# Turned-back groups moved in the inversion, passes written out, and identity products added to the scan

**Profiler page.** How to read it: one execution, slowest core, us unless ns; L and a number is a source line. 1 busy time by engine, 2 the same in 40 slices (tenths; PEclk the granted TensorE clock), 3 DMA queues, 4 the chain that set the end, 5 groups by cost and what they waited for, 6 DMA issues and landing times. The chain is left out here.

```text
span 1917.6 us, 69127 instructions
## 1 busy us (share of the span) xinstructions
PE 1589.1 (83%) x26412; PEld 1315.3 (69%) x26413; DVE 1118.4 (58%) x3420; ACT 775.8 (40%) x1805; POOL 746.3 (39%) x944
## 2 busy tenths in 40 slices
PE   5499999999477778577786788877876899999995
PEld 5499999999245565355653557545565799999994
DVE  7546444444267687776767767767765446444442
ACT  2243333333267235672345733456433343333331
POOL 2554422222064551545515454236453124422221
PEclk9999999999679898798888986779977899999998
DMA  9554323222200100001000010000100753432334
GB/s 303 186 166 86 75 50 49 44 50 44 60 5 15 59 22 23 6 11 62 22 23 4 7 68 22 22 2 9 45 18 29 237 137 62 83 66 45 50 50 110
DMA packets 84243, 116.34 MB, mean 61 GB/s; under 512 B 12952, under 2 KB 74464, under 8 KB 82016
## 3 DMA queue, kind: packets, MB, share of 16 engines
q1 hardware_dynamic: 56224, 76.27, 12.8%
q0 software_dynamic: 27360, 37.80, 11.1%
q10 hardware_dynamic: 544, 0.86, 0.1%
HBM read 64.87 MB, written 54.21 MB: 62 GB/s over the span
## 5 line engine op out<-in xcount | busy, mean ns | idle before, releaser
L1059 POOL DMA_INDIRECT x<-ffn_yout,ffn_place x142 | 222.6, 1568 | 531.3 <-DVE ffn_yout L991 459.3
L997 DVE TENSOR_TENSOR ffn_inner<-ffn_inner,ffn_bank 128x512 f32<-128x512 f32 x142 | 97.6, 687 | 349.0 <-PE ffn_bank L871 346.6
L871 PE MATMUL ffn_bank<-ffn_tileT,ffn_gate_now 128*128 128x128 f32 x2272 | 279.8, 277 | 0.0
L871 PE MATMUL ffn_bank<-ffn_tileT,ffn_up_now 128*128 128x128 f32 x2272 | 276.9, 275 | 0.0
L952 ACT ACTIVATE ffn_inner<-ffn_bank 128x512 f32<-128x512 f32 x142 | 84.8, 597 | 458.7 <-PE ffn_bank L871 458.6
L881 PE MATMUL ffn_bank<-ffn_w,ffn_inner 128*128 x1136 | 268.9, 380 | 1.7 <-DVE ffn_yout L991 1.7
L871 PEld LDWEIGHTS ffn_bank<-ffn_tileT,ffn_gate_now 128*128 128x128 f32 x2272 | 268.1, 194 | 0.1
L871 PEld LDWEIGHTS ffn_bank<-ffn_tileT,ffn_up_now 128*128 128x128 f32 x2272 | 265.2, 192 | 0.0
L881 PEld LDWEIGHTS ffn_bank<-ffn_w,ffn_inner 128*128 128x128 f32 x1136 | 205.0, 190 | 24.4 <-issue 2.5
L814 ACT COPY ffn_gate_now<-ffn_w 128x1024 f32 x142 | 148.4, 1045 | 29.5 <-issue 21.9
L814 DVE COPY ffn_up_now<-ffn_w 128x1024 f32 x142 | 98.8, 696 | 52.5 <-issue 41.5
(11 more groups left out here) (550 smaller groups left out, 3152.8 us busy)
## 6 DMA issues: line engine op xcount, KB each, us to landing
ffn_w<-in_w1t_dram SPq DMA_DIRECT2D x16, 1024.0 KB, 5.3
ffn_tile<-xs SPq DMA_DIRECT2D x122, 130.0 KB, 2.1
ffn_w<-in_w2t_dram SPq DMA_DIRECT2D x16, 512.0 KB, 6.5
ffn_x<-in_x_dram SPq DMA_DIRECT2D x16, 256.0 KB, 5.7
x<-ffn_x SPq DMA_DIRECT2D x16, 256.0 KB, 6.0
pass_xa<-x SPq DMA_DIRECT2D x12, 256.0 KB, 3.3
pass_xr<-x SPq DMA_DIRECT2D x12, 256.0 KB, 2.7
x<-pass_xr SPq DMA_DIRECT2D x12, 256.0 KB, 2.2
```

The costliest lines, as they stand in the source:

```text
L871: t = pe.matmul(bank[:, i * P:(i + 1) * P], half_now[half][b][:, k, i * P:(i + 1) * P], rowsT[b][:, k * P:(k + 1) * P], start=(k == 0), st ...
L997: dve.tensor_tensor(inner[b][:, :], inner[b][:, :], p_u[b][:, :], ALU.mult).then_inc(s_act, 1)
L1059: pool.indirect_dma_start(total, bass.IndirectOffsetOnAxis(ap=place[b][:, 0:1], axis=0), yout[b][:, :], None, compute_op=ALU.add).then_inc ...
```

**Starting point.**

| what | value |
|---|---|
| median of 3 runs | 1935.14 us (1928.75 to 1939.04) |
| profiled execution | 1919.41 us, its span 1917.6 us |
| TensorE (PE) busy | 1589.1 us, 83% |
| VectorE (DVE) busy | 1118.4 us, 58% |
| ScalarE (ACT) busy | 775.8 us, 40% |
| GpSimd (POOL) busy | 746.3 us, 39% |

**Task.**

```python
def step(S, inp):
    g, a_t, b_t, k_t, v_t, q_t = inp
    bS = jnp.einsum('bhk,bhkv->bhv', b_t, S)
    S = jnp.exp(g)[..., None] * S + a_t[..., None] * bS[:, :, None, :] + k_t[..., None] * v_t[:, :, None, :]
    o = jnp.einsum('bhk,bhkv->bhv', q_t, S)
    return (S, o)
_, o = jax.lax.scan(step, S0, seq)
...
x = x + 0.5 * _L0_ffn_ref(_layernorm(x, axis=-1), L0_ffn_w1, L0_ffn_w2, L0_ffn_router_w)
x = x + _L0_attn_ref(_layernorm(x, axis=-1), ...)
x = x + 0.5 * _L0_ffn_ref(_layernorm(x, axis=-1), L0_ffn_w1, L0_ffn_w2, L0_ffn_router_w)
```

**Change tried.** The loop over three passes is written out as three bodies. In `invert`, the first product gets a list of terms of its own (terms 1 and 2 are added on VectorE first, so nine sums in place of ten), the second keeps its ten; the eight turn-backs that stood between the first product's sums now stand behind that product (three) or between the second's sums (five), and ScalarE copies their banks in a matching order. In `scan`, TensorE multiplies the identity by a broadcast column of itself into an unused PSUM bank: three times 512 columns as the scan opens, and 128 columns after each step's last products.

```diff
--- before.py
+++ after.py
@@ -1244,8 +1244,8 @@
             between(nc, sb, sem, psum, None, 0, env, {"o": None, "xr": None, **first_rows}, routing, setup)
             clear(nc, sems)
         begin.close()
-        with nc.Fori(0, PASSES - 1) as s:
-            one("pass", s, s + 1)
+        for s in range(PASSES - 1):
+            one(f"pass{s}", s, s + 1)
         one("end", PASSES - 1, None)
         clear(nc, kept)
 
@@ -1884,9 +1884,10 @@
     SIZES = (2, 4, 8, 16)
     SMALL = sum(2 * (2 * m - 1) for m in SIZES[:-1])
 
-    TERMS = (0, 1, 2, 3, 5, 7, 9, 11, 15, 13)
-    FORMED = (1, 2, 3, 7, 10, 13, 16, 19, 21, 22)
-    PRODUCT, PARTS = FORMED[-1], len(TERMS)
+    TERMS = ((0, 1, 3, 5, 7, 9, 11, 15, 13), (0, 1, 2, 3, 5, 7, 9, 11, 15, 13))
+    FORMED = ((1, 5, 8, 11, 14, 17, 20, 22, 23), (1, 2, 3, 7, 10, 13, 16, 19, 21, 22))
+    REUSED = ({7: 1, 8: 2, 10: 3, 12: 4, 14: 5}, {7: 1, 8: 2, 9: 3, 10: 4, 12: 5, 14: 6})
+    PARTS = len(TERMS[0])
     ring = [pr[:, i, :] for i in range(3)] + [zz[:, :]] + [
         a_top[:, :, :].rearrange("p g x -> p (g x)")[:, i * HQ * CT * CT:(i + 1) * HQ * CT * CT] for i in range(3)]
 
@@ -2032,15 +2033,13 @@
             for x in range(CT):
                 if (p, x) == (0, 4):
                     eng.wait_ge(s_ev, GROUPS)
-                if 7 <= x <= 10:
-                    eng.wait_ge(s_acc, PARTS * p + x - 6)
-                elif x in (12, 14):
-                    eng.wait_ge(s_acc, PARTS * p + x // 2 - 1)
+                if x in REUSED[p]:
+                    eng.wait_ge(s_acc, PARTS * p + REUSED[p][x])
                 step(one(x))
-                if x in (5, 7, 9, 11, 13):
+                if x in (5, 7, 9, 11, 13) or (p, x) == (0, 3):
                     step(two(x - 2))
             step(two(CT - 3))
-        assert n[0] == SMALL + 2 * PRODUCT
+        assert n[0] == SMALL + FORMED[0][-1] + FORMED[1][-1]
 
     with nc.Block() as block:
 
@@ -2073,13 +2072,13 @@
 
             def total(p, y):
 
-                x = TERMS[y]
-                pe.wait_ge(s_inv, SMALL + PRODUCT * p + FORMED[y])
+                x = TERMS[p][y]
+                pe.wait_ge(s_inv, SMALL + FORMED[0][-1] * p + FORMED[p][y])
                 if p == 0:
                     for half in range(2):
                         heads = slice(half * HQ // 2, (half + 1) * HQ // 2)
                         t = pe.matmul(z_sum[:, heads, :, 0:CT - x], ident[:, :], term(x)[:, heads, :, 0:CT - x],
-                                      start=(y == 0), stop=(y == PARTS - 1), skip_group_check=True)
+                                      start=(y == 0), stop=(y == len(TERMS[p]) - 1), skip_group_check=True)
                 else:
                     H = CT // 2
                     if x < H:
@@ -2116,14 +2115,14 @@
             pe.wait_ge(s_aq, 3)
             for y in range(PARTS):
                 total(0, y)
-                if 1 <= y <= 4:
-                    back(y - 1)
-                if y == 5:
+            for n in range(3):
+                back(n)
+            for y in range(len(TERMS[1])):
+                total(1, y)
+                if y == 4:
                     pe.wait_ge(s_tc, 2)
-                if 5 <= y <= 8:
-                    back(y - 1)
-            for y in range(PARTS):
-                total(1, y)
+                if 3 <= y <= 7:
+                    back(y)
             pe.wait_ge(s_tc, 3)
             back(8)
             back(9)
@@ -2197,11 +2196,13 @@
             act.wait_ge(s_inv, SMALL)
             compact(slice(0, CT), slice(0, SUB))
             compact(slice(CT, SUB), slice(CT, SUB))
-            for n in range(8):
+            for n in range(6):
                 back(n)
-            act.wait_ge(s_acc, PARTS + TERMS.index(CT // 2 - 1) + 1)
+            act.wait_ge(s_acc, PARTS + TERMS[1].index(CT // 2 - 1) + 1)
             compact(slice(CT, CT + CT // 2), slice(0, CT), x_sum[0])
-            act.wait_ge(s_acc, 2 * PARTS)
+            for n in range(6, 8):
+                back(n)
+            act.wait_ge(s_acc, PARTS + len(TERMS[1]))
             compact(slice(CT + CT // 2, SUB), slice(0, CT), x_sum[1])
             for n in range(8, 12):
                 back(n)
@@ -2223,7 +2224,7 @@
 def scan(nc, sb, sem, psum, s, env, z, nxt):
 
 
-    k, q, kb, v, eg, ek, ta, S = (env[n] for n in "k q kb v eg ek ta S".split())
+    k, q, kb, v, eg, ek, ta, S, ident = (env[n] for n in "k q kb v eg ek ta S ident".split())
     o, xa, stats, s_pre, s_nxt = (z[n] for n in ("o", "xa", "stats", "pre", "nxt"))
     NT = BATCH * PT // P
     HC = CHAINS // 2
@@ -2326,6 +2327,13 @@
 
                         tiles(lambda c, r: pe.matmul(b_p[f][r, c, SUB:RO], U[f][r, c, :], ar[b][r, ch + c, :],
                                                      start=False, stop=(c == HC - 1), skip_group_check=True)).then_inc(s_d[f], 1)
+                    spin(128)
+
+                def spin(columns):
+                    pe.matmul(psum[7][:, 0:columns], ident[:, :], ident[:, 0:1].to_broadcast([P, columns]), start=True, stop=True)
+
+                for n in range(3):
+                    spin(512)
                 with pe.Fori(0, UN // 2) as j:
                     for b in range(2):
                         step(2 * j + b, b)
```

**Estimate beforehand.** Between the FFN stages the kernel was taken as bound by chains crossing engines; -7 (passes) - 5 (inversion) - 6 (scan steps) + 3 (scan openings) = -15 us gave 1920 us, 8 in 10 between 1903 and 1938.

**Outcome.** The kernel now needs 1.6% less time.

The changed kernel took 1903.26 us (median of 6 executions, 1900.9 to 1905.95) beside 1934.35 us for the kernel before (6 executions, 1928.75 to 1941.7). The ratio is 0.9837, with a 95% interval of 0.9813 to 0.9861: 31 us, or 1.6%, faster. The profiled execution of after took 1900.9 us (span 1899.1 us), that of before 1919.41 us.

What follows compares the result with a forecast made beforehand.

Steps and rivals of the forecast that it cites:

- The inversion: Inversion, four passes: VectorE's 3.21 us wait before the second product falls to about 1 us; saves 5 us in all.
- The sum: Whole kernel: the separate savings and losses add up to -15 us, so 1920 us.
- The identity products: Scan: 128-column products save 5 to 8 us over four scans; 512-column ones at openings lose 2 to 3 us.
- The written-out passes: Jumps between passes: VectorE's idle 4.55 us falls to 1.10 us at two jumps back, saving about 7 us.
- The way to the other side: Scan: extra product delays 64 steps 0.25 us each, clock stays, openings cost 8 us: 1947 us; over 0.5% slower 0.08.

**Why the prediction was wrong.**

The forecast was 1920 us, between 1903 and 1938, faster; measured were 1903.26 us. The direction held. The gain of 31 us was twice the forecast 15, and the time lies at the very edge of the range. The main cause of the measured outcome is the reordered inversion, beside parts that help it: it takes the pace of the inversion's first product away from TensorE, whose clock is often low there, and only with that does the clock that the identity products keep up in the scans pay in full. With one part put back at a time the kernel took 1918.8 us (inversion), 1915.3 us (loop) and 1911.1 us (no identity products) beside 1903.3 us: 15.6, 12.0 and 7.8 us, together more than 31. The inversion and the identity products are worth more beside each other (15.6 against 6.2 us, and 7.8 against 4 us or less); the written-out passes are not, with 13 us alone and 12.0 us beside the rest. Between the inversion's share and the loop's the executions don't clearly decide, as they were 3.5 us apart with spreads of 12 and 8 us. All these shares carry some 4 us, since the kernel before itself had medians of 1934.4, 1930.4 and 1931.8 us in three sets of executions.

- **The inversion, the term that was furthest off.** The step was: VectorE waits 3.21 us for TensorE before the second product, about 1 us of it should stay, against one addition more, so 1 to 1.5 us net in each of four passes, 5 us in all. The wait did fall to 1.27 us. But the row was read in the one pass that ran at the full clock, and the wait at the end is not all that TensorE holds up. The first product took 16.9 us in that pass and 18.6 us in the other three, at a clock of 0.91; the new order takes 15.8 us at 0.89 and at 1.00. The second product gives back 0.9 us in each pass (72.1 for 68.5 us in four), as five turn-backs of 0.6 us now stand between its sums. So the new order is worth only some 0.2 us net in a pass at the full clock, and 1.9 us at 0.91. With the old inversion back in the changed kernel three of the four first products took 21.9 us at a clock of 0.77 and 0.78, and the four together 84.4 us, where the new order had 64.5 us: 16.3 us net in the traces and 15.6 us in the medians. Without identity products the same reordering was worth 6.2 us (1917.25 to 1911.07 us). How much of it comes from moving the turn-backs, and how much from the sum that was dropped, was not tried.
- **The sum.** The terms were added as if each could be priced alone. The two that meet at the clock cannot be: in the two traces of before and after, the inversion's net gain is 4.6 us (first products 72.7 to 64.5 us, second 68.5 to 72.1 us). That is near the forecast 5, but by luck, as three of its four passes were not like the one that was read. With the identity products in both kernels it was 15.6 us, more than three times as much.
- **The identity products.** The step was: 5 to 8 us saved in the steps, 2 to 3 us lost at the openings, so 3 us in all; 7.8 us were measured. The loss was about right in the trace (0.45 us at each opening, 1.8 us), and at the full clock the steps grew by 0.1 us or less. What was too small is the clock's recovery: 0.93 to 0.97 in the scans against 0.65 to 0.88 without the products, 277.1 against 289.8 us in the four scans' traces, where 5 to 8 us were forecast for them. And the forecast took this as a saving of its own, which it isn't: with the old inversion, the identity products alone brought 3.7 us (ratio 0.9981, interval 0.9959 to 1.0002), and on top of the written-out passes nothing (1918.8 against 1917.3 us). In one trace of each, the scans were 6 to 7 us shorter and the first products 8 us longer: the clock was low during the inversion's first product instead, where TensorE set the pace. As one of the four first products was as long (21.9 us) with the passes written out and no identity product, it is not shown that the identity products cause the low clock there.
- **The written-out passes.** The step was: two jumps at 3.45 us, 7 us. The traces show just this, 0.9 us of idle time in place of 3.9 to 4.6. The medians say more: 13 us with the passes written out alone (5 to 17 us by the interval) and 12.0 us with the loop put back. The 5 us beyond the jumps stand inside the passes, where the one trace with the loop has slightly lower clocks; whether the loop causes them stays open.
- **The way to the other side.** It was that the 128-column product, with its switch from 32x32 tiles to the full array, would hold up each step by 0.25 us. It does not: the product lasts 0.49 us, twice the 0.25 us of the forecast, and still ends within the wait for the state, and two steps at the full clock start 4.08 us apart, where 3.97 us were read before.
- **The profile read as typical.** All prices came from an execution of 1919 us of a kernel whose median was 1935 us. That difference is half of the measured gain, and the two traces themselves differ by only 18.5 us. It goes with the clock: in 20 further executions of the kernel before the time went from 1921.5 us at a mean clock of 0.909 to 1938.3 us at 0.888. A term that depends on the clock had to be priced at the low level too.

The Trainium skill, page "TensorE: Matmul & The Clock Gate", section "What's actually happening", says that TensorE's default is the throttled clock, that recent activity releases it, and names two levels, full and half. The traces agree in direction: added products went with a higher mean clock in every execution (0.920 to 0.929 in all kernels that have both kinds, against 0.884 to 0.914 in all that have none). The busy share of a stretch alone did not tell its clock here, as the windows of the last section show.

**What to carry to other kernels.**

Where the granted clock of TensorE wanders, look at each stage for the engine that sets its pace at the low clock, not at the clock of the one profile. Move work off TensorE, or out from between the results that another engine waits for, until that other engine sets the pace. Here the stage then took 15.8 us at a clock of 0.89 as at 1.00, and 1.4 us more at 0.72, where the old order lost 5 us at 0.77. Price parts that change the same engine's clock together, not one by one. Filler products belong in a wait that is longer than they are, and their worth has to be measured beside the rest of the change. If the profiled execution is at the edge of the timed ones, price by the spread as well as by the trace.

**What the runs showed of the hardware.**

A mostly busy TensorE did not bring the clock up. In the kernel with the passes written out alone, windows of the first scan (columns as above):

```profile
658.00:664.00 6.00, 5.38 (x240) 4.85 (x244) 3.53 (x13) 2.17 (x9) 2.38 (x6) 0.50 0.02 4
664.00:670.00 6.00, 5.07 (x247) 4.49 (x241) 4.15 (x16) 1.48 (x6) 2.31 (x6) 0.50 0.00 0
670.00:676.00 6.00, 5.23 (x263) 4.67 (x259) 3.87 (x14) 1.76 (x8) 3.09 (x9) 0.50 0.16 44
```

For 18 us TensorE was busy 84 to 90% with products on 32x32 tiles, and the clock stayed at 0.50, the lower of its two levels (1.2 of 2.4 GHz). In after, with one full-array product in each step, the clock of the first scan fell to 0.50 as well, but it was back at the full level after the first steps and stayed there:

```profile
666.00:670.00 4.00, 3.66 (x166) 3.17 (x168) 2.14 (x9) 1.25 (x5) 1.35 (x4) 0.50 0.00 0
670.00:674.00 4.00, 3.20 (x202) 2.68 (x194) 3.14 (x11) 1.31 (x6) 1.72 (x5) 0.97 0.00 0
674.00:678.00 4.00, 3.24 (x194) 2.62 (x184) 3.18 (x11) 1.37 (x6) 2.09 (x7) 1.00 0.24 65
678.00:724.00 46.00, 37.58 (x2203) 30.65 (x2192) 37.93 (x131) 16.19 (x66) 23.28 (x59) 1.00 0.06 17
```

Whether added products on 32x32 tiles would do the same was not tried.

The jump back of a hardware loop with a long body cost 2.9 to 3.6 us of VectorE's time (idle 3.88 to 4.55 us in the three kernels with the loop) beyond the 0.9 us without one. Its cause was not tried either.
